# Contractions of 96, 97, 16 and 17 rows padded with zeros to 128 and 32

**Profiler page.** How to read it: one execution, slowest core, us unless ns; L and a number is a source line. 1 busy time by engine, 2 the same in 40 slices (tenths; PEclk the granted TensorE clock), 3 DMA queues, 4 the chain that set the end, 5 groups by cost and what they waited for, 6 DMA issues and landing times.

```text
span 974.8 us, 16418 instructions
## 1 busy us (share of the span) xinstructions
PE 770.0 (79%) x5452; PEld 583.6 (60%) x5453; DVE 518.8 (53%) x1730; ACT 306.7 (31%) x689; POOL 240.6 (25%) x303
## 2 busy tenths in 40 slices
PE   2477489979778897877898887968775499999993
PEld 2336366456657554766656465745454388989893
DVE  4666567664678664567866276880134333333330
ACT  0023231714423262423235333422222033333331
POOL 3403012520013531001362100240001323333332
PEclk9677777989778798967879895878855599999998
DMA  7930000000000100000130000036002212222220
GB/s 225 412 144 8 1 1 12 11 1 2 1 1 34 40 2 1 2 1 1 50 25 1 1 2 1 10 128 204 0 1 98 74 27 42 35 41 40 40 33 10
DMA packets 29587, 42.97 MB, mean 44 GB/s; under 512 B 5327, under 2 KB 24349, under 8 KB 29518
## 3 DMA queue, kind: packets, MB, share of 16 engines
q1 hardware_dynamic: 19156, 30.59, 9.2%
q0 software_dynamic: 8752, 9.07, 5.8%
q10 hardware_dynamic: 1610, 2.40, 0.7%
HBM read 20.64 MB, written 22.09 MB: 44 GB/s over the span
## 4 chain that ended last, share of the span: by engine, by line
issue 42%; PE 30%; POOL 13%; DVE 7%; DMA 5%; ACT 1%; SPq 1%; POOLq 0%; DVEq 0%; ACTq 0%
PE qa L1785 13%; PE qc L1785 12%; POOL slots L525 3%; PE qc L1788 3%; POOL arena_w L438 3%; DMA out<-qk_T 2%; PE qa L1788 1%; POOL arena_b L508 1%; POOL tk L464 1%; DMA tok_no<-in_tok_no 1%; POOL hb L486 1%; POOL rs_a L472 1%; POOL tk L461 1%; DMA arena_w<-in_word_emb,idx_cur 1%; DVE arena_w L1416 1%
## 5 line engine op out<-in xcount | busy, mean ns | idle before, releaser
L1785 PE MATMUL qc<-arena_w,big 128*128 x468 | 82.8, 327 | 1.4 <-DVE qk_T L1765 1.4
L1785 PEld LDWEIGHTS qc<-arena_w,big 128*128 128x128 f32 x468 | 75.1, 190 | 2.1 <-issue 2.0
L1785 PE MATMUL qa<-arena_b 128*128 128x128 f32 (+2 forms) x688 | 73.7, 289 | 1.1 <-DVE arena_b L1760 0.7
L995 ACT ACTIVATE big<-qa,arena_b 128x128 f32<-128x128 f32 x156 | 43.2, 375 | 94.6 <-PE qc L1785 71.7
L1785 PEld LDWEIGHTS qa<-arena_b 128*128 128x128 f32 (+2 forms) x688 | 65.0, 192 | 9.7 <-issue 3.9
L1754 DVE COPY arena_b<-qc 128x256 f32<-128x256 f32 x39 | 16.6, 425 | 97.5 <-PE qc L1788 97.5
L607 POOL DMA_INDIRECT out<-qk_T x39 | 60.9, 1563 | 21.6 <-POOL spare L606 12.7
L1416 DVE TENSOR_REDUCE arena_w<-qc 128x6 f32<-128x768 f32 x28 | 25.7, 952 | 74.6 <-PE qc L1785 74.6
L1785 PE MATMUL qa<-w_l,nT 96*128 96x384 f32 (+1 forms) x128 | 54.6, 595 | 0.0
L1785 PE MATMUL qc<-qk_T 17*128 17x128 f32 (+2 forms) x680 | 38.0, 356 | 14.6 <-DVE qk_T L1422 11.2
L508 POOL TENSOR_TENSOR arena_b<-arena_w,ck 128x576 f32<-128x576 f32 x16 | 18.5, 1165 | 123.7 <-PE qa L1788 66.0
(11 more groups left out here) (349 smaller groups left out, 1672.6 us busy)
## 6 DMA issues: line engine op xcount, KB each, us to landing
slots<-xk SPq DMA_DIRECT2D x1, 13192.0 KB, 40.8
arena_e<-in_w SPq DMA_DIRECT2D x8, 579.0 KB, 5.5
arena_w<-in_w SPq DMA_DIRECT2D x8, 576.0 KB, 9.4
qk_T<-slots SPq DMA_DIRECT2D x39, 97.0 KB, 1.9
out<-hb SPq DMA_DIRECT2D x16, 96.0 KB
arena_e<-in_W ACTq DMA_DIRECT2D x2, 576.0 KB
out<-qk_T POOLq DMA_INDIRECT x39, 3.5
w_l<-in_w_l SPq DMA_DIRECT2D x1, 603.0 KB
```

The source lines that it names most:

```text
L995: i = A(hTm[:, u % 2, j, :], PS[u % 2][:, j % 2, j // 2 * 128:j // 2 * 128 + 128], ACT.Gelu, bias=w1s[u % 3][:, F + FJ // 2 * 128 + j:F + ...
L1785: return nc.tensor.matmul(o, l, r, start=start, stop=stop)
```

**Starting point.**

- time, median of 3 runs: 975.67 us (975.59 to 979.45)
- profiled execution: own time / span: 976.74 us / 974.8 us
- mean granted TensorE clock: 0.831
- PE busy: 770.0 us (79%), 5452 instructions
- PEld busy: 583.6 us (60%)
- DVE / ACT / POOL busy: 518.8 / 306.7 / 240.6 us
- HBM read / written: 20.64 / 22.09 MB

**Reference program.**

```python
h = tok(x, itok)                       # word + position embedding, LN, gated with wvec[ids] @ g2b_w.T + g2b_b (75 -> 192)
h = h + L0_attn(layernorm(h))          # linear attention with prefix sums; projections q, k, v, u, gate and Wo
h = h + L0_ffn(layernorm(h))           # 15% of the tokens get attention (Wq, Wk, Wv, Wo), the others (n + s * pooled) @ Wm + bm;
                                       # then gelu(ln(.) @ W1 + bf1) @ W2 + bf2, 192 -> 768 -> 192
h = h + L1_attn(layernorm(h))          # q = h V_Q U_Q + bias; logits = (q M_U)(M_V k) / 4; softmax; times v
h = h + L1_ffn(layernorm(h))           # top-2 of 8 experts, each gelu(x w1 + b1) w2 + b2
```

**Patch.** Tiles and weights that stand on the contracted side get 128 partitions instead of 96 or 97. The host pads the weights with zero rows, and the kernel fills the added rows of the activations with zeros once at the start (the row of ones is written afterwards). Weights whose 97th row had a DMA of its own are loaded by one DMA. The logits of the second attention contract 32 rows of each row group; the added rows are zero in queries and keys already, since their weights have zero columns there.

```diff
+KR = 128
...
-        w_g2b = sb("w_g2b", [97, D])
-        w_l0 = sb("w_l0", [CW, C, 4 * D + 3 * H])
-        w_l0o = sb("w_l0o", [CW, C, D])
+        w_g2b = sb("w_g2b", [KR, D])
+        w_l0 = sb("w_l0", [KR, C, 4 * D + 3 * H])
+        w_l0o = sb("w_l0o", [KR, C, D])
...
-        w_fq = sb("w_fq", [CW, C, D])
-        w_fk = sb("w_fk", [CW, C, D])
-        w_fv = sb("w_fv", [97, C, D])
-        w_fm = sb("w_fm", [97, C, D])
-        w_1q = sb("w_1q", [97, C, H, 32])
-        w_1k = sb("w_1k", [97, C, H, 32])
-        w_1v = sb("w_1v", [97, C, H, HD + 1])
-        w_gate = sb("w_gate", [CW, C, NE])
+        w_fq = sb("w_fq", [KR, C, D])
+        w_fk = sb("w_fk", [KR, C, D])
+        w_fv = sb("w_fv", [KR, C, D])
+        w_fm = sb("w_fm", [KR, C, D])
+        w_1q = sb("w_1q", [KR, C, H, 32])
+        w_1k = sb("w_1k", [KR, C, H, 32])
+        w_1v = sb("w_1v", [KR, C, H, HD + 1])
+        w_gate = sb("w_gate", [KR, C, NE])
...
-        w_up = arena_e7[0:CW, 0:C * F].rearrange("p (c n) -> p c n", c=C)
+        w_up = arena_e7[:, 0:C * F].rearrange("p (c n) -> p c n", c=C)
...
-        w_fo = arena_e7[0:97, C * F + FJ * D:2 * C * F].rearrange("p (c n) -> p c n", c=C)
+        w_fo = arena_e7[:, C * F + FJ * D:2 * C * F].rearrange("p (c n) -> p c n", c=C)
...
-        mT = part(arena_b, ct, [C, G * 128], 97)
+        mT = part(arena_b, ct, [C, G * 128])
...
-        xT = sb("xT", [97, C, G * 128])
-        nT = sb("nT", [97, C, G * 128])
-        gT = sb("gT", [97, G, 128])
+        xT = sb("xT", [KR, C, G * 128])
+        nT = sb("nT", [KR, C, G * 128])
+        gT = sb("gT", [KR, G, 128])
...
-        sT = sb("selT", [CW, C, G, KSEL + 1])
+        sT = sb("selT", [KR, C, G, KSEL + 1])
...
-        ctxT = sb("ctxT", [97, C, G, KSEL])
+        ctxT = sb("ctxT", [KR, C, G, KSEL])
...
-        V_EMPTY, V_TAU = 2, 20
-        V_MQK, V_UM, V_FOLDED = 21, 22, 30
-        V_SETUP = 35
+        V_EMPTY, V_TAU = 2, 24
+        V_MQK, V_UM, V_FOLDED = 25, 26, 34
+        V_SETUP = 39
...
         def tiles(engine, do):
...
-            load(w_g2b[0:96, :], a["g2b"][0:96], ld_tok)
-            load(w_g2b[96:97, :], a["g2b"][96:97], ld_tok)
+            load(w_g2b[:, :], a["g2b"], ld_tok)
...
-            pool.wait_ge(ld_tok, 96)
+            pool.wait_ge(ld_tok, 80)
...
-                load(dst[0:CW, :, :], a[n][0:CW], ld_ffn)
-            for dst, n in ((w_fv, "fWv"), (w_fo, "fWo"), (w_fm, "fWm")):
-                load(dst[96:97, :, :], a[n][96:97], ld_ffn)
+                load(dst[:, :, :], a[n], ld_ffn)
...
             def sel_evac(ta):
...
-                    A(sT[:, c, :, :], PA[0:CW, c, 0:G * (KSEL + 1)].rearrange("p (b k) -> p b k", b=G), ACT.Identity,
+                    A(sT[0:CW, c, :, :], PA[0:CW, c, 0:G * (KSEL + 1)].rearrange("p (b k) -> p b k", b=G), ACT.Identity,
...
             def q_evac(ta):
...
-            step(fill(gT[64:96, :, :], 0.0))
-            step(fill(gT[96:97, :, :], 1.0))
-            step(fill(xT[96:97, :, :], 1.0))
-            step(fill(nT[96:97, :, :], 1.0))
-            step(fill(ctxT[96:97, :, :, :], 1.0))
+            step(fill(gT[64:KR, :, :], 0.0))
+            step(fill(xT[CW:KR, :, :], 0.0))
+            step(fill(nT[CW:KR, :, :], 0.0))
+            step(fill(ctxT[CW:KR, :, :, :], 0.0))
+            step(fill(sT[CW:KR, :, :, :], 0.0))
...
+            step(fill(gT[96:97, :, :], 1.0))
+            step(fill(xT[96:97, :, :], 1.0))
+            step(fill(nT[96:97, :, :], 1.0))
+            step(fill(ctxT[96:97, :, :, :], 1.0))
...
-            dve.wait_ge(ld_tok, 96)
+            dve.wait_ge(ld_tok, 80)
...
-            pe.wait_ge(ld_tok, 96)
+            pe.wait_ge(ld_tok, 80)
             def w(turn, name, n):
...
             def inc(ins, name):
...
-            def both(o, l, r, rows=(CW, CW)):
+            def both(o, l, r, rows=(KR, KR)):
...
-                    inc(both(psl(PB, b, D), lambda c: nT[:, c, tok(b)], lambda c: w_fv[:, c, :], KC), "v2p")
+                    inc(both(psl(PB, b, D), lambda c: nT[:, c, tok(b)], lambda c: w_fv[:, c, :]), "v2p")
             def select(ta):
...
-                    inc(both(psl(PA, b, D), lambda c: mT[:, c, tok(b)], lambda c: w_fm[:, c, :], KC), "mix")
+                    inc(both(psl(PA, b, D), lambda c: mT[:, c, tok(b)], lambda c: w_fm[:, c, :]), "mix")
             def probs_T(ta, hf):
...
             def selected(ta, hf):
...
-                    inc(both(psl(PB, b, D)[0:KSEL, :], lambda c: ctxT[:, c, b, :], lambda c: w_fo[:, c, :], KC), "asel_p")
+                    inc(both(psl(PB, b, D)[0:KSEL, :], lambda c: ctxT[:, c, b, :], lambda c: w_fo[:, c, :]), "asel_p")
             def attn(ta, hf):
...
-                inc(both((PD, PC, PD)[j // 2][:, j % 2, :], lambda k: w_up[:, k, j * 128:(j + 1) * 128], lambda k: xT[0:CW, k, :]),
+                inc(both((PD, PC, PD)[j // 2][:, j % 2, :], lambda k: w_up[:, k, j * 128:(j + 1) * 128], lambda k: xT[:, k, :]),
...
             def ffn_down(tb, b):
...
-                         lambda k: xT[:, k, :], KC), "qk1")
+                         lambda k: xT[:, k, :]), "qk1")
             def v1_rows(tb, hf):
...
-                             lambda c: w_1v[:, c, :, :].rearrange("p h d -> p (h d)"), KC), "v1p")
+                             lambda c: w_1v[:, c, :, :].rearrange("p h d -> p (h d)")), "v1p")
             def logits(tb, b, wide=False):
...
                     for i_ in range(4):
-                        r = slice(32 * i_, 32 * i_ + HD)
+                        r = slice(32 * i_, 32 * i_ + 32)
                         i = mm(sec(b, wide)[:, i_, j * 128:(j + 1) * 128], q1k1[r, 0, j, tok(b)], q1k1[r, 1, j, tok(b)])
...
                     for i_ in range(4):
-                        r = slice(32 * i_, 32 * i_ + HD + 1)
+                        r = slice(32 * i_, 32 * i_ + 32)
                         i = mm(sec(b, wide)[:, i_, j * 128:(j + 1) * 128], q1k1[r, 1, j, tok(b)], q1k1[r, 0, j, tok(b)])
...
-                pe.wait_ge(ld_ffn, 224)
+                pe.wait_ge(ld_ffn, 176)
...
-    d["g2b"] = np.zeros((97, D), np.float32)
+    d["g2b"] = np.zeros((KR, D), np.float32)
...
     def by_rows(m):
-        return m.reshape(C, CW, -1).transpose(1, 0, 2)
+        return np.pad(m.reshape(C, CW, -1).transpose(1, 0, 2), ((0, KR - CW), (0, 0), (0, 0)))
     def biased(m, bias):
-        r = np.zeros((97, C, m.shape[1]), np.float32)
-        r[0:CW], r[96, 0] = by_rows(m), bias
+        r = by_rows(m)
+        r[CW, 0] = bias
...
```

**Outcome.** Change in run time: -3.1%.

The changed kernel takes 948.58 us (median of 9 runs, 942.91 to 950.09), the kernel before 977.1 us (median of 10); the ratio is 0.9694, 95% interval 0.9671 to 0.9718, so 3.1% faster. The ratios in this document are estimated from fast runs alone and differ a little from the quotients of the medians (here 0.9708). The profiled execution of the changed kernel took 950.63 us, with a span of 948.8 us against 974.8.

A forecast was written before the change was run, and what follows sets the result against it. The prediction took TensorE to bound the kernel where the change acts. 10 us in the last stage plus 15 in the joint stages made 25 us, of which it counted on 11: 966 us, between 948 and 978.

The forecast's parts named there:

- Zero rows add no time and give none at an unchanged clock: TensorE matmuls: time follows columns, so at an unchanged clock the change is worth nothing; only the granted clock can move.
- the half-empty rows of the heads: Heads of 16 and 17 rows half fill 32-row groups; filling them was expected to bring 2.4 GHz to part of the stretches.
- Three joint turns give 5 us each, 15 in all: Each joint stage has a cold stretch like 420 to 430 us; turned, some 5 us each, 15 in all.
- The last stage gives 10 us if its logits turn: Last stage: about 2.8 us per sequence for logits, value product and transposes; with 3.5 sequences cold, 10 us.
- the 25 us: All cold stretches turned, in the last stage and the three joint stages: 25 us.
- I count on under half, 11 us: Discount on 25 us: DVE and ACT links of the chain stay and some stretches stay cold, leaving 11 us.
- The larger loads cost 2 us at the start, partly hidden: Padded weight loads: an estimated 0.7 MB more, about 2 us at some 400 GB/s, partly hidden behind the token chain.

**Why it came out faster, and by more than predicted.**

The main cause: TensorE's granted clock. The mean went from 0.831 to 0.877 of 2.4 GHz in the profiled executions because the matmuls contract more rows, though the added rows are zeros. With the tiles, loads and fills padded but the matmuls on their old rows the time was that of before (ratio 1.0008, interval 0.9985 to 1.0031); with the attention heads alone on 32 rows instead of 16 and 17 it was 0.9751, with the 96- and 97-row contractions alone on 128 it was 0.9803, with both 0.9694. No matmul got cheaper at a given clock: 24 logits matmuls took 0.95 us at the higher level and 1.66 us at the lower, with 17 rows as with 32, and 16 matmuls of the output projection took 2.87 us at the higher level with 96 rows as with 128. The profiled executions line up by clock: 0.831 with 974.8 us, 0.841 with 972.0 (padded setup alone), 0.858 with 958.1 (long contractions alone), 0.861 with 956.5 (heads alone), 0.877 with 948.8 (the change). Single runs do not line up as well: with the heads alone one took 954.43 us at 0.882, with the whole change one took 947.22 us at 0.876. So the mean over the span is a sign of the gain and not its measure.

The Trainium skill's page "TensorE: Matmul & The Clock Gate" says in its section "What's actually happening" that "the default state is throttled, and activity releases the throttle". The trace agrees as far as it goes: the two levels are there in this case's windows, 0.50 and 1.00, and a stretch without any matmul (735 to 740 us in the changed kernel) stood at 0.50.

The prediction was 966 us, some 10 us less than the 975.67 us measured for the kernel before until then; the medians lie 28.5 us apart. The range of 948 to 978 us holds the 948.58 us only just. Point by point:

- *Zero rows add no time and give none at an unchanged clock; what can move is the granted clock, and the half-empty rows of the heads are part of why stretches stand at 0.50.* Right, and shown by the times just given.
- *Three joint turns give 5 us each, 15 in all, if every cold stretch turns.* They gave 5.4, 7.6 and 6.3 us, some 19 in all, but not by the heads alone, for which they were priced: in the profiled execution with the heads alone they gave 2.9, 7.3 and 2.3 us, 12.5 in all. The 5 us was also a little high as worked out: a stretch of 10 us shortened by 1.66 to 0.95 loses 4.3. In the changed kernel 2.1 to 2.3 us per turn lie between the output projection and the key projection (17.8 to 15.4 us in turns 1 and 3, to 15.7 in turn 2): the 16 output projection matmuls took 5.4 us before and about 3 after. With the heads alone on 32 rows they took 2.87 us on their old 96 rows, and with 128 rows but the old heads 5.4 to 5.5 us, so what sped them up was the clock left by the logits ahead of them.
- *The last stage gives 10 us if its logits turn.* It gave 1.9: its first logits ran at the higher level, and from about 684 us on the clock was at 0.50, where it stayed to the stage's end. The same logits with 32 rows ran at 1.00 from about 701 us in the kernel with the heads alone, and the stage took 4.1 us less there than in the change (79.9 against 84.0). So this term was possible but not granted; what tips it one way or the other is open.
- *Of the 25 us "I count on under half, 11 us", because links of the chain on DVE and ACT stay and some stretches stay cold.* This is the step that failed, in two ways. First the discount: the 25 us was the price of the heads alone, and the heads alone gave 24 us (2.5% of 978.7). That the sum came out so near is partly luck, since in the profiled execution, the slowest of the four, they gave 18 us, 12.5 in the joint turns and 6 in the last stage; but that too is well over half. Second, the 96- and 97-row contractions were given no term, without a reason: alone they gave 19 us (2.0% of 978.7). The two parts do not add up: 24 and 19 us alone, 30 together (3.1% of 977.1). In the profiled executions they gave 12.5 and 12 us alone and 19 together in the joint turns, 6 and 2 alone and 2 together in the last stage.
- *The larger loads cost 2 us at the start, partly hidden.* They cost nothing that shows: the first output projection came 1.4 us earlier in the changed kernel's trace, and the padded setup alone was not measurably slower.

What stays open: how the gain grows with the rows. Long contractions of 112 rows alone gave 0.9857 (0.9817 to 0.9898), heads of 24 rows alone 0.9855 (0.9786 to 0.9923); both are below no padding, but neither is clear of its full padding, and one of the four runs with 24 rows, left out of that ratio, took 980.96 us. What tips the last stage's clock is open too.

**What to carry to other kernels.**

Where TensorE's clock is at the lower level although it is busy, look at how many rows its matmuls contract: rows of zeros up to the end of the row group or of the array cost no matmul time, and here they bought 3% for 0.7 MB more read from HBM (20.64 to 21.36 MB). Price the stretches at the lower level by the same instruction at both levels, count also the work that follows a stretch, and don't add up the gains of two measures on the clock, which here overlapped (24 and 19 us alone, 30 together). Profile more than one variant before believing a single stretch's clock, since the same logits were seen at both levels.

**What was not expected of the hardware.**

- Contracting more rows raised the clock though every added product was zero, and within the same 32-row group: heads from 16 and 17 to 32 rows took the mean clock from 0.841 to 0.861 in the profiled executions with otherwise equal kernels (medians over all their runs 0.833 and 0.873).
- The last stage's logits of 32 rows stood at 0.50 in one kernel and at 1.00 in another, for about 27 and about 19 us. The 11 executions of the changed kernel show a spread of similar size: 942.91 and 943.81 us at mean clocks of 0.887 and 0.886, the others 947.22 to 950.63 us at 0.876 to 0.884. That those two runs had the last stage at the higher level is a guess, as they left no trace.
